# A recommendation tower on one core: another order of the TensorE work behind the table lookups, fewer filler products, and the first ids in a DMA of their own

### What is the reference?

```python
e = jnp.stack([tbl_0[ids[:, 0]], tbl_1[ids[:, 1]], ..., tbl_25[ids[:, 25]]], axis=1)
combined = jnp.concatenate([e, r_dense_x[:, None, :]], axis=1)      # 512 x 27 x 128
interact = jnp.einsum('bfd,bgd->bfg', combined, combined)
z = interact[:, TRIU_I, TRIU_J]                                     # 512 x 351
h = jnp.concatenate([z, r_dense_x], axis=1)                         # 512 x 479
h = jnp.maximum(h @ W_top1 + b_top1, 0.0)                           # 512 x 512
h = jnp.maximum(h @ W_top2 + b_top2, 0.0)                           # 512 x 256
y = h @ W_top3                                                      # 512 x 1
```

### What was edited?

Four things. The ids of the first eight gathers, with the tables' first rows, come in a DMA of nine columns issued first; the other ids come later on ScalarE's queue, and the row numbers are computed in two pieces. The ids of the first hot table move from ScalarE's queue to SyncE's, behind the small DMA. Behind the lookups the products whose result nobody reads stand behind four rounds in place of seven. The rest of the TensorE work is interleaved anew, so that between `turn_block(r)` and `gram_round(r)`, which needs ScalarE's copy, other work stands; the same holds between most steps of the net. A second group of eight unused transposes (`keep_warm`) is added ahead of round 14.

```diff
-            sp.dma_start(ids_sb[:, :], ids).then_inc(ids_in, 16)
+            sp.dma_start(ids_sb[:, 0:1 + SOON], ids[:, 0:1 + SOON]).then_inc(soon_ids_in, 16)     # SOON = 8
+            load_hot_ids(0)
...
             pool.wait_ge(rows_at_set, 1)
             for k in range(GATHERS):
+                if k == SOON:
+                    pool.wait_ge(rows_at_set, 2)
...
-            dve.wait_ge(ids_in, 16)
-
-            nc.vector.tensor_scalar(rows_at[:, :], ids_sb[:, 0:GATHERS], ids_sb[:, GATHERS:GATHERS + 1], None, ALU.add
-                                    ).then_inc(rows_at_set, 1)
+
+            def set_rows_at(first, last):
+
+                nc.vector.tensor_scalar(rows_at[:, first:last], ids_sb[:, 1 + first:1 + last], ids_sb[:, 0:1], None,
+                                        ALU.add).then_inc(rows_at_set, 1)
+
+            dve.wait_ge(soon_ids_in, 16)
+            set_rows_at(0, SOON)
...
             onehots(0, range(HALF, DVE_LOOKS))
+            dve.wait_ge(ids_in, 16)
+            set_rows_at(SOON, GATHERS)
...
-            for t in range(LAST):
-                turn(t)
-                layer3(t)
+            turn(0)
+            turn(1)
+            layer3(0)
+            layer3(1)
+            turn(2)
+            layer3(2)
...
-            act.dma_start(hot_ids_all[:, 0, :], hot_ids[0:1, :].to_broadcast((P, BATCH))).then_inc(hot_ids_in[0], 16)
             nc.scalar.preload_act_table(ACT.Relu)
+            act.dma_start(ids_sb[:, 1 + SOON:1 + GATHERS], ids[:, 1 + SOON:1 + GATHERS]).then_inc(ids_in, 16)
...
+            empty_block(7)
             pack(0)
             back(0)
-            empty_block(EARLY)
+            empty_block(8)
             layer1(0)
-            for t in range(1, LAST):
-                r = TILE_ROUNDS * (t + 1)
-                empty_block(r)
-                pack(t)
-                empty_block(r + 1)
-                back(t)
-                layer1(t)
-                empty_block(r + 2)
-                if t < LAST - 1:
-                    empty_block(r + 3)
+            empty_block(9)
+            pack(1)
+            back(1)
+            empty_block(10)
+            layer1(1)
+            empty_block(11)
+            pack(2)
+            empty_block(12)
+            back(2)
+            layer1(2)
+            empty_block(13)
+            empty_block(14)
...
-            for r in range(EARLY):
+            for r in range(TILE_ROUNDS - 1):
                 gram_round(r)
                 keep_busy()
+            gram_round(3)
+            turn_block(7)
+            keep_busy()
+            gram_round(4)
+            turn_block(8)
             back(0)
+            gram_round(5)
             layer1(0)
-            turn_block(EARLY)
+            gram_round(6)
+            turn_block(9)
+            gram_round(7)
             layer2(0)
-            gram_round(EARLY)
-            for t in range(1, LAST):
-                r = TILE_ROUNDS * (t + 1)
-                turn_block(r)
-                gram_round(r)
-                turn_block(r + 1)
-                back(t)
-                gram_round(r + 1)
-                layer1(t)
-                turn_block(r + 2)
-                layer2(t)
-                gram_round(r + 2)
-                if t < LAST - 1:
-                    turn_block(r + 3)
-                    gram_round(r + 3)
+            gram_round(8)
+            turn_block(10)
+            back(1)
+            gram_round(9)
+            layer1(1)
+            gram_round(10)
+            turn_block(11)
+            layer2(1)
+            gram_round(11)
+            turn_block(12)
+            back(2)
+            gram_round(12)
+            layer1(2)
+            turn_block(13)
+            layer2(2)
+            gram_round(13)
+            turn_block(14)
+            keep_warm(WAIT_WARM)
+            gram_round(14)
```

More of the change, by code:

```diff
@@ L22 @@
 SAMPLES = P // COLD
+SOON = 8
 GATHERS = BATCH // SAMPLES
@@ L70, in tower @@
         onehot = [sb(f"onehot{v}", [P, LOOKS, BATCH], f32r) for v in range(BUFS)]
-        ids_sb = sb("ids_sb", [P, GATHERS + 1], i32)
+        ids_sb = sb("ids_sb", [P, 1 + GATHERS], i32)
         rows_at = sb("rows_at", [P, GATHERS], i32)
@@ L107, in tower @@
         gram_blank = sem("gram_blank")
-        ids_in, dense_in = sem("ids_in"), sem("dense_in")
+        soon_ids_in, ids_in, dense_in = sem("soon_ids_in"), sem("ids_in"), sem("dense_in")
         rows_at_set = sem("rows_at_set")
@@ L603 @@
     arrays = {
-        "ids": np.ascontiguousarray(np.concatenate([cold, first], axis=1)),
+        "ids": np.ascontiguousarray(np.concatenate([first, cold], axis=1)),
         "hot_ids": np.ascontiguousarray(ids[:, HOT_TABLES].T),
```

### Where does the old version spend its time?

The page is one execution under the profiler, slowest core; times in us unless marked ns, Lnnn a source line. Parts: engine busy times, 40 slices in busy tenths (PEclk is TensorE's granted clock), DMA queues, the critical chain, the costliest instruction groups (busy, mean ns, idle before and its releaser), DMA issues.

```text
span 110.5 us, 3337 instructions
## 1 busy us (share of the span) xinstructions
PE 96.8 (88%) x1460; PEld 75.4 (68%) x1460; DVE 52.7 (48%) x114; ACT 53.2 (48%) x84; POOL 68.2 (62%) x70
## 2 busy tenths in 40 slices
PE   4859989999799999997899579597999689999991
PEld 4746657887587887873556249485897468988880
DVE  3199979989999889920023000035003230036321
ACT  4084998789859789854002010415332370512320
POOL 2087778778788777776777767777777763000000
PEclk9999999999999999999999999999999999999999
DMA  2899785989999798112222221221212122000000
GB/s 62 234 353 300 238 297 175 255 296 315 236 269 360 263 316 250 53 52 52 49 64 64 50 53 47 64 59 49 53 47 76 49 53 53 0 0 6 0 0 1
DMA packets 6670, 14.40 MB, mean 130 GB/s; under 512 B 1920, under 2 KB 2176, under 8 KB 6656
## 3 DMA queue, kind: packets, MB, share of 16 engines
q1 hardware_dynamic: 4464, 9.74, 27.0%
q0 software_dynamic: 2048, 4.20, 14.4%
q10 hardware_dynamic: 144, 0.26, 1.1%
HBM read 14.19 MB, written 0.00 MB: 128 GB/s over the span
## 4 chain that ended last, share of the span: by engine, by line
PE 63%; POOL 13%; DMA 8%; ACT 6%; issue 6%; DVE 2%; DVEq 0%
POOL emb L204 13%; PE gram_ps L448 12%; PE gram_ps L414 8%; PE gram_ps L424 8%; PE back_ps L496 7%; PE block_ps L439 6%; PE mlp_ps L490 5%; DMA emb<-table_rows,rows_at 5%; DMA ids_sb<-ids 4%; PE back_ps L480 4%; PE mlp_ps L480 4%; ACT feats_t L327 3%; PE gram_ps L562 2%; PE mlp_ps L477 2%; PE mlp_ps L571 2%
## 5 line engine op out<-in xcount | busy, mean ns | idle before, releaser
L204 POOL DMA_INDIRECT emb<-table_rows,rows_at x64 | 67.6, 1056 | 23.2 <-issue 19.2
L225 DVE TENSOR_SCALAR onehot<-hot_ids_all,row_of 128x512 fp32r<-128x512 int32 x70 | 28.8, 479 | 0.2 <-DMA hot_ids_all<-hot_ids 0.2
L414 PE MATMUL gram_ps<-onehot,table_hi 128*128 128x512 f32 x80 | 22.8, 405 | 2.1 <-DVE onehot L225 1.6
L424 PE MATMUL gram_ps<-onehot,table_lo 128*128 128x512 f32 x80 | 21.8, 395 | 0.3
L448 PEld LDWEIGHTS gram_ps<-feats_t 128*27 128x27 f32 x1024 | 11.1, 104 | 11.2 <-issue 5.9
L414 PEld LDWEIGHTS gram_ps<-onehot,table_hi 128*128 128x128 f32 x80 | 14.3, 188 | 6.3 <-ACT table_hi L330 1.9
L424 PEld LDWEIGHTS gram_ps<-onehot,table_lo 128*128 128x128 f32 x80 | 14.6, 188 | 4.6 <-DVE table_lo L233 1.5
L448 PE MATMUL gram_ps<-feats_t 128*27 128x27 f32 x1024 | 13.4, 192 | 3.5 <-ACT feats_t L327 2.3
L267 DVE TENSOR_TENSOR h<-mlp_ps,b_sb 128x256 f32<-128x256 f32 x3 | 1.3, 424 | 31.8 <-PE mlp_ps L490 31.8
L323 ACT COPY feats_t<-gram_ps 128x512 f32<-128x512 f32 x10 | 12.1, 1213 | 6.5 <-PE gram_ps L424 6.5
L327 ACT COPY feats_t<-block_ps 128x512 f32<-128x512 f32 x15 | 9.1, 604 | 11.4 <-PE block_ps L439 11.3
(11 more groups left out here) (66 smaller groups left out, 78.8 us busy)
## 6 DMA issues: line engine op xcount, KB each, us to landing
table<-tbl SPq DMA_DIRECT2D x9, 512.0 KB, 4.2
hot_ids_all<-hot_ids SPq DMA_DIRECT2D x9, 256.0 KB, 5.2
emb<-table_rows,rows_at POOLq DMA_INDIRECT x64, 3.1
w_sb<-w SPq DMA_DIRECT2D x4, 256.0 KB, 5.1
table<-tbl SPq DMA_DIRECT2D x2, 256.0 KB, 4.8
w_sb<-w SPq DMA_DIRECT2D x1, 512.0 KB, 4.9
hot_ids_all<-hot_ids ACTq DMA_DIRECT2D x1, 256.0 KB, 4.5
dense_sb<-dense SPq DMA_DIRECT2D x1, 256.0 KB, 6.8
```

The costliest lines, as they stand in the source:

```text
L204: nc.gpsimd.indirect_dma_start(emb[:, k, :], None, table_rows, bass.IndirectOffsetOnAxis(ap=rows_at[:, k:k + 1], axis=0),).then_inc(rows_i ...
L225: nc.vector.tensor_scalar(onehot[v][:, c, :], hot_ids_all[:, j, :], row_of[:, c:c + 1], None, ALU.is_equal).then_inc(dve_onehots, 1)
L414: nc.tensor.matmul(look_ps[v], table_hi[v][:, c, :], onehot[v][:, c, :], start=(c == 0), stop=False)
L424: last = nc.tensor.matmul(look_ps[v], table_lo[v][:, c, :], onehot[v][:, c, :], start=False, stop=(c == LOOKS - 1))
```

### How long did it take before?

| what | us |
|---|---|
| median of 3 runs (112.82 to 117.24) | 113.01 |
| the profiled execution, its own time | 112.36 |
| its span | 110.5 |
| TensorE busy in the span | 96.8 (88%) |
| GpSimd busy in the span | 67.6 in 64 gathers |
| lookups end, last one emptied (chain of waits) | 50.6 |
| from 60.0 to 73.0: TensorE busy | 9.86 of 13.0 |
| from 73.0 to 87.0: TensorE busy | 12.37 of 14.0 |
| from 87.0 to 99.6: TensorE busy | 11.71 of 12.6 |
| first product of `layer1(0)` at 66.22: TensorE idle before it | 0.57 |
| a tile's products turned (L252, L253, L255), from 87.83 to 89.44 | 1.6 |
| a tile's packing copy on ScalarE (L351), from 89.48 | 0.81 |
| granted TensorE clock, every one of 40 slices | full (9 of tenths) |

### Faster or slower?

Run time went down by 3.9%.

The changed kernel took 108.49 us (median of 4 runs, 107.88 to 111.86), the kernel before 112.91: a ratio of 0.961, with an interval of 0.955 to 0.967. The profiled execution took 107.89, its span 106.1.

What follows compares the result with a forecast made beforehand. TensorE was taken to bound behind the lookups, gathers nearly so: 8.4 - 3.0 = 5.4 us net, about 0.5 later for the table, smaller overlaps counted, taken as 6 us less, so 107.0 of 113.01; range 105.2 to 108.8.

Steps and rivals of the forecast that it cites:

- TensorE is the limit behind the lookups: Behind the lookups TensorE, not the gathers, bounds; up to 5.2 us can leave its order before gathers bound the end.
- The sum of TensorE's work, 5.4 us net: On TensorE behind the lookups, 8.4 us of products and waits leave and 3.0 us come, net 5.4 us.
- three fillers of 1.05: On TensorE, three useless products of 1.06 us each leave, 3.2 us.
- The waits for ScalarE's copies: Between a round's turning and its products, five waits of 0.70 us leave TensorE, given as 3.4 us.
- The new wait for the third tile's packing: TensorE waits about 2 us, as the third tile's turning back stands one block behind its last round.
- eight more unused transposes: Added to TensorE's work, costing 1.0 us.
- The last step, from that sum to 107.0: TensorE reaches the last round at about 93.5 in place of 99.6, 6 us less, with the 10.9 us tail untouched.
- smaller overlaps: On TensorE, further overlaps bring the last round a little before 94.7; no separate size given.
- The gathers start earlier and carry that to the end: Nine-column ids land 1 to 2 us sooner; 63 back-to-back gathers carry that on, the last landing near 93.
- The table for the first lookup, issued one DMA later: At the first lookup, its table is issued one DMA later, about 0.5 us.
- The clock, the strongest way to the other side: TensorE's clock falls for the tail, some 8 us of products take twice as long, giving 115 us; slower overall 0.02.

### Why was the prediction right, and where its steps missed?

The main cause of the measured gain is TensorE's program between the lookups and the last round. It took 48.9 us before (50.66 to 99.58) and 43.6 after (51.54 to 95.17). With the new order and four filler products in place of seven, and the ids as before, the kernel took 107.7 to 107.8 us against 112.2 to 113.5 of the kernel before on the same chip, which is the whole gain; with the ids part alone it took 113.3 to 114.6, no gain (ratio 1.011, interval 0.991 to 1.032). The measured 108.49 lies 1.5 us above the forecast of 107.0 and close to the upper end of its range, 108.8, and two errors inside the forecast's sum offset each other.

**TensorE is the limit behind the lookups.** Right. The row it was read from is the last round's turning at 99.58 with the last gather landing some 5 us ahead. In the profile of a run of 107.89 us the changed kernel's TensorE waits for no rows at all, and with the last eight gathers left out it ran in 107.9 to 108.4, no shorter: rows were not what held its best runs. The margin is thin, though. The last rows landed at about 94.9, for four transposes that started from 95.17 to about 95.5, so the two limits lie as close together as the forecast had them. In longer runs of the changed kernel TensorE did wait for rows, but for those of rounds turned earlier: 2.24 us at 42.95 and 1.33 at 52.78 in a run with six more transposes at the start, and never for the last round.

**The sum of TensorE's work, 5.4 us net.** It came out at 5.3, in part by luck. Its terms: three fillers of 1.05 are gone, 3.2 us. The waits for ScalarE's copies between a round's turning and its products were put at five times 0.70, which is 3.5 and was written as 3.4; the waits by line show 2.3 in four, so this term was too large by 1.1, because behind two rounds a turning back of pairs already stood in the gap. What made up for it was no term of the sum: an idle time before a filler of 1.4 us, for which the trace names no releaser, became 0.6, and another such one of 0.3 went. All idle time in this stretch went from 5.8 (2.3 + 1.2 + 0.6 + 1.4 + 0.3) to 2.9 (2.3 + 0.6). The new wait for the third tile's packing was foreseen at about 2 us and measured 2.26; eight more unused transposes cost 0.96 (92.60 to 93.56). So 3.2 + 2.9 - 1.0 = 5.1, of the 5.3 seen.

**The last step, from that sum to 107.0.** This missed. The prediction had 5.4 less 0.5 for a later first table, so 4.9, and then rounded the gain up to 6 us for "smaller overlaps" that no row showed. The measured gain of the span is 4.4. The sum as it stood would have given 113.0 - 4.9 = 108.1, beside a measured 108.49 and a best run of 107.88.

**The gathers start earlier and carry that to the end.** The first half held: the row numbers are there 2.3 us earlier (2.61 against 4.90) and so is the first gather. The second failed: the last gather starts at 92.1 against 91.3, since the 64 of them were busy 70.9 us and not 67.6. Among the lookups gathers are held while VectorE works: one that takes 0.94 us in the quiet stretch took 4.00, from 0.11 us behind the start of a subtraction to 0.12 us behind the last of seven one-hot columns, and all six gathers of 3.6 us or more in the traces end 0.11 to 0.13 us behind such a column. This is read from the times; no run took VectorE's work away. How many are held, and for how long, differs from trace to trace, and a start 2.3 us earlier puts about two more gathers (2.3 / 1.25) ahead of or among that work; the last one started at 91.3, 92.0 and 93.3 in the three profiles with the ids as before, and at 92.1 to 97.6 in the five complete ones with the early ids. The Trainium skill says in "SBUF — State Buffer", under "Who interferes with whom", that a VectorE instruction in one of its 2-port modes contends with GpSimd for a shared pair of ports, and that whoever issues first has the pair for the whole instruction while the other is blocked. In the same page's "A bandwidth-pool intuition that's wrong (but worth ruling out)" the Trainium skill has a DMA issued from GpSimd blocked until the end of VectorE's instruction plus about 115 ns. The trace agrees in the 0.12 us, but not in the length: here one gather was held over eight VectorE instructions and not one, and no row tells in which mode they ran.

**The table for the first lookup, issued one DMA later.** This was put at 0.5 us. The first lookup came 0.3 later (6.95 against 6.66), and the lookups ended 0.9 later. Most of that is not the table's but TensorE's pace at the start: its first twelve lookup products took 4.44 us in the changed kernel's profile (6.95 to 11.39) and 3.43 before (6.66 to 10.09). It need not be charged to the ids part either, since with the ids as before two other profiles have 4.88 and 4.32 us for the same twelve, and in the first of them the lookups ended 0.7 later too. So the kernel before was profiled in a run with a fast start, and of the 0.9 us by which the 4.4 between the two profiles fall short of the stretch's 5.3, most is this difference between runs.

**The clock, the strongest way to the other side.** A fall to the lower level for the whole tail was put at 8 us, and that did not happen. But the prediction's reason, that gaps of 1.2 us had not lowered the clock, did not cover the new ones. In the first profile of the changed kernel the granted clock was 0.64 of full from 7 to 10 us, after 2.1 us idle; in another run of the same program the row of the clock is full there, though the first eight products took 3.58 us (7.26 to 10.84) against 2.17 before (6.66 to 8.83), and it fell to 0.54 from 85.8 to 89.0, so nearly all of that stretch at the lower level, behind the new wait of 2.26, which made the next stretch 1.3 us longer. With six more transposes at the start, and 1.2 us idle, it was full throughout the profiled run, and the first eight products took 2.02 (6.70 to 8.72). The Trainium skill says in "TensorE: Matmul & The Clock Gate", under "What's actually happening", that the clock has the two levels 2.4 and 1.2 GHz, and that the same kernel has a different number of products at the lower one from run to run. The runs here agree, with the same 2.26 us wait harmless in one and costly in the other.

**Which part of the order pays.** By rows, three fillers are 3.2 of the 5.3 us. Runs show less. Putting them back took the changed kernel to 110.6 to 111.1, 1.3 us above its median on that chip (1.7 between the shortest runs), and taking them out of the kernel before gave one undisturbed run of 110.2, 2.0 to 2.3 below that kernel's three shortest. So the fillers are about half of the gain of 4.4; how exactly it divides stays open, since the runs' spread is as large as the remainder.

### What carries over to other kernels?

Sum the idle time by the view of waits, not one row times the number of its repetitions, and stop at the sum: what isn't in a row is not in the gain. When the limit is one engine's program order, filler products cost time (three of 1.05 us each by rows, 1.3 to 2.3 us for the three between runs), and work from another stage between a producer and its consumer hides the round trip; look at once for the one place where the new order leaves too little between them (here 0.6 us of other work under a chain of 2.9). An earlier start of a stream that another engine can hold is worth nothing until the holds are counted. And compare two profiles stretch by stretch: here the two differ by 1.0 us in their first twelve products, and so do two profiles whose programs are the same up to there.

### What was not expected of the hardware?

A gather on GpSimd took up to 4.4 us beside an unbroken run of VectorE work, against 0.94 alone, and was held over more than one instruction: a hold of 4.00 us spans a subtraction and seven one-hot columns, and ends 0.12 us behind the last of these although VectorE's next subtraction follows at once. One program with one wait of 2.26 us ran on at the full granted clock in one run, and at 0.54 for the next 3.2 us in another. And at the start of an execution the row of the granted clock can be full while the first eight lookup products take 3.58 us in place of 2.17.
